# A fourth slot for test rows, and work moved and halved on VectorE, in a graph network block on eight cores

## The chip, the cores and the metric

The chip is a Trainium2 (trn2). The program runs on all 8 of its cores. The metric is the device time in microseconds of the slowest core; given times are medians over runs.

## The reference

The input is a matrix x of 2048 rows and 512 columns and an adjacency matrix adj of 2048 x 2048 whose few non-zero entries are products d_i * d_j of degree factors. Four layers follow, each `x = layernorm(x + f(x))`:

```
f0: A = D ((adj + adj.T) / 2 + I) D, D the inverse root of its row sums;  y = adj @ A @ x
f1: attention over given pairs where adj is exactly 1, the diagonal always in, applied to x
f2: 4-bit quantised x times 3-bit quantised weight, relu, quantised, then adj @ support
f3: q, k, v from x;  z = q k.T / sqrt(512) * adj, zeros become -10000;  relu(softmax(z) @ v)
```

For an adj of this structure f1 leaves only the diagonal, so it gives x back; the kernel tests the structure on the device. Three large products with the pattern of adj carry the work, and an attention over the neighbours of the core's own rows ends it.

## The kernel before

Each core owns 2 tiles of 128 rows (`OWN`), given to it in front. The code at hand is the path for a structured adj (`structured`, run with CT = 8 tiles and CHUNKS = 2): the kernel keeps the 0/1 pattern B of adj in SBUF, and the product with adj is B times scaled rows. All operands of products are pairs of fp16 tiles, a high and a low part: ScalarE writes the high one, VectorE the low one (value minus high).

The work has three stages.

First product (up to about 139 us): rows of adj stream in through three slots (`stage`, `SLOTS = 3`), VectorE turns them into B (L737), ScalarE sums them, TensorE multiplies (L1306, L1325).

Second product (139 to 262 us): for each of 16 tiles m TensorE multiplies B with v2 (L1325), VectorE sums (`summed_up`, L887), takes moments (L879, L880), GpSimd makes the reciprocal root in two steps (L464, L465), VectorE normalises and quantises (L895 to L901); TensorE turns the quantised tile (L1350), ScalarE copies the turned tile out (L572), TensorE multiplies with the weight (L1358). Beside it the structure of adj is tested: 14 units of rows, two loads each, the row of adj.T ("turned") and the row of adj ("plain"), loads 16 to 43 in SP's queue through the same slots. VectorE compares the two (`symmetric`, L829), scales the plain one (`scaled`, L836), and ScalarE squares it twice (L550, L552). A slot is free again when its row was compared (turned) or squared (plain): `slot_free`. Load n waits for the slot of load n - 3.

Third product (262 to 347 us): only for CT = 8 tiles, the own two and six chosen ones, whose rows of adj.T are gathered by GpSimd (L489) and compared with zero on VectorE (`compared`, L997) into `b_slots`; TensorE turns these (`turn_b`, L1442), ScalarE copies the turned pattern out (`turned`, L631), TensorE multiplies (`third`, L1425). Per tile VectorE sums (`x3_made`, L1062), takes moments, waits for GpSimd (L511, L512) and normalises (L1074); ScalarE writes the high part (`x3_high`, L635), VectorE the low one (`x3_low`, L1078), TensorE turns both (`turn_x`, L1463), ScalarE copies them out (`xT_out`, L639). `own_rows` (L1050) makes the own rows of adj for one tile, two instructions. Behind tile 3 TensorE makes the query (L1475), behind tile 4 the product with the key weight (L1486), behind tile 5 the scores of the first four tiles (L1510), behind tile 7 those of the last four.

End (from about 340 us): `scored` multiplies scores with the own rows (L1127) and takes their maximum with a mask (L1130); ScalarE takes exponentials (L653) and the high part (L656), VectorE the low part (`p_low`, L1143); TensorE turns the numerators (`turn_p`, L1527), VectorE copies them out (`pT_out`, L1149), TensorE weighs x3 with them (`weigh`, L1539); the weighed rows are scaled (L1224), turned again (L1597) and multiplied with the value weights (`values`, L1610); VectorE adds (L1243), takes moments (L1246) and normalises (L1249). `wv` holds the value weights: its high part is ScalarE's (L687), its low part VectorE's (L1188, the bias L1192).

The order on each engine is written out by hand: an engine runs its list in order, and every step waits on named semaphores. These few lines set the order around the change in the third product on VectorE:

```
            x3_made(0)
            for m in range(1, CT):
                x3_made(m)
                x3_low(m)
                if m == 1:
                    for t in range(OWN + 1):
                        own_rows(t)
                    bias_pair()
                if OWN <= m < CT - 1:
                    own_rows(m + 1)
                compared(m + 3)
```

Of the kernel before, what the change touches and what calls it, by code (L numbers as in the profile page):

```python
# [41 lines left out]
SLOTS = 3  # L42
MISS = 1e-11
# [22 lines left out]
VERDICT_AT = 2  # L66
CHOICE_AT = 11
# [104 lines left out]
def structured(nc, mem, a, x2_dram, rows_dram, out, flag, out_stored, CT, CHUNKS):  # L172
# [32 lines left out]
    stage = [carve(32768 + 8192 * s, [N], FP32) for s in range(SLOTS)]  # L205
    wraw = pair_b[:, T - K4:T].rearrange("p k h d -> p (k h d)").bitcast(FP32).rearrange("p (k d) -> p k d", d=D)
# [83 lines left out]

    def landed(n):

        return 16 * sum(1 if i < T else len(CHECK_UNITS[(i - T) // 2]) for i in range(n % SLOTS, n + 1, SLOTS))

    CHECK = T
# [4 lines left out]
    def slot_part(i, plain):  # L300

        u = unit_of[i]
        at = i * P if i == CHECK_UNITS[u][0] else 0
        return stage[(CHECK + 2 * u + plain) % SLOTS][:, at:at + N - i * P]

# [44 lines left out]

    UNITS = [(i, c) for i in range(OWN) for c in range(CHUNKS - 1)] + [(i, CHUNKS - 1) for i in range(OWN)]
    EARLY = OWN * (CHUNKS - 1)
    free_first, free_last = CT % 2, (CT - 1) % 2
    pT_bank, last_pv_bank, attT_bank = (2, free_first), (free_last, 3), (4, free_first, 5, free_last)
# [7 lines left out]
    with nc.Block() as block:  # L362
        @block.sync
        def _(sp):
            jump_ahead(sp)
            for n in range(LOADS):
                if n >= SLOTS:
                    for name, value in slot_free(n - SLOTS):
                        sp.wait_ge(S(name), value)
                arrived = S(f"rows_in{n % SLOTS}")  # L370
# [147 lines left out]
        def _(act):  # L518
# [140 lines left out]
            for m in range(OWN, CT):  # L659
# [63 lines left out]
        def _(dve):  # L723
# [101 lines left out]
            def symmetric(i):  # L825

                for n in (CHECK + 2 * unit_of[i], CHECK + 2 * unit_of[i] + 1):
                    dve.wait_ge(S(f"rows_in{n % SLOTS}"), landed(n))
                dve.scalar_tensor_tensor(turned_slot(i), turned_slot(i), 1.0, plain_slot(i), ALU.mult, ALU.not_equal,  # L829
                                         accum_out=asym[:, i:i + 1]).then_inc(S("asym"), 1)  # L830
# [222 lines left out]
            def x3_made(m):  # L1053
# [6 lines left out]
                if m >= OWN:  # L1060
# [73 lines left out]

            def bias_of(bias, largest):
# [9 lines left out]

            def pT_out(n):
# [7 lines left out]
            for m in range(1, CT):  # L1154
                x3_made(m)
                x3_low(m)
                if m == 1:
                    for t in range(OWN + 1):
                        own_rows(t)
                    bias_pair()  # L1160
                if OWN <= m < CT - 1:
                    own_rows(m + 1)
                compared(m + 3)
                if m == VERDICT_AT:
                    verdict()
                if m == Q_AT:
# [20 lines left out]
            dve.wait_ge(S("wv_high"), 1)  # L1187
            dve.scalar_tensor_tensor(wv[:, 1].rearrange("p a b -> p (a b)"), wv_raw.rearrange("p a b -> p (a b)"),  # L1188
                                     S64, wv[:, 0].rearrange("p a b -> p (a b)"), ALU.mult, ALU.subtract)\
                .then_inc(S("wv_low"), 1)  # L1190
            dve.wait_ge(S("bv_high"), 1)
            dve.scalar_tensor_tensor(bv[:, 1, :], bv_raw, S64, bv[:, 0, :], ALU.mult, ALU.subtract)\  # L1192
                .then_inc(S("bv_low"), 1)
            for i in range(OWN):
                scored(CHUNKS - 1, i)
# [20 lines left out]
            pT_out(EARLY + 1)  # L1216
# [21 lines left out]
            def finished(i):  # L1238
                dve.wait_ge(S("values"), i + 1)
                dve.wait_ge(S("own_x3"), i + 1)  # L1240
                dve.wait_ge(S("att_low"), i + 1)

                dve.scalar_tensor_tensor(att[i], psum[:, 6 + i, :], 0.0, h3buf[i], ALU.max, ALU.add)\  # L1243
                    .then_inc(S("h4_made"), 1)
                dve.wait_ge(S("h4_made"), i + 1)
                chained(dve.bn_stats(stats, att[i]))  # L1246
                dve.bn_aggr(mv, stats).then_inc(S("aggr"), 1)
                dve.wait_ge(S("rstd"), T + CT + i + 1)
# [11 lines left out]
            att_low(1)  # L1260
            finished(0)
            dve.wait_ge(S("good_sum"), 1)
            dve.tensor_scalar(flag[0:1, 0:1], psum[0:1, 2, 0:1], T - 0.5 / P, None, ALU.is_lt).then_inc(S("flag"), 1)
            finished(1)

        @block.tensor
        def _(pe):
# [231 lines left out]
            def scores(c, i, first, end):  # L1499

                pe.wait_ge(S("xT_made"), end)
                n = c * OWN + i
# [5 lines left out]
                for part, other in PARTS:  # L1508
                    for k in range(K4):
                        last = pe.matmul(psum[:, z_bank[i], first * P - c * CHUNK:end * P - c * CHUNK],  # L1510
# [4 lines left out]
                if end == CJ * (c + 1):  # L1515
                    last.then_inc(S("z"), 1)

            def turn_p(n):
# [10 lines left out]
                last.then_inc(S("pT_psum"), 1)  # L1529

# [16 lines left out]
            for m in range(OWN, CT):  # L1547
                third(m, range(0, 8))
                if m == OWN:
# [6 lines left out]
                    turn_x(1)  # L1556
# [57 lines left out]

            pe.wait_ge(S("wv_low"), 1)
# [9 lines left out]
            pe.wait_ge(S("pT_made"), len(UNITS))  # L1625
# [1281 lines left out]
```

## Time and profile before

| | us |
|---|---|
| three runs, median (lowest, highest) | 385.21 (384.41, 386.81) |
| the profiled execution's own time | 383.0 |
| its span on the slowest core (core 4) | 379.8 |
| spans of all cores | 376.2 to 379.8 |
| TensorE busy | 354.0 (93%) |
| VectorE busy | 273.6 (72%) |
| ScalarE busy | 168.1 (44%) |
| GpSimd busy | 69.9 (18%) |

Span means from the first to the last instruction of a core; the execution's own time has the start and the end around it too. L12 is line 12 of the kernel before. PE is TensorE, DVE VectorE, ACT ScalarE, POOL GpSimd, SP the engine whose queue issues most loads. TensorE's busy time counts pipelined matmuls, so a busy TensorE is not one at its peak.

### The profile page before, as it was taken

To read this page: it belongs to the slowest core of one execution; us is meant where nothing else is said; L and a number is where in the kernel's file an instruction comes from. 1 tells how busy PE (TensorE), PEld (TensorE's weight loads), DVE (VectorE), ACT (ScalarE), POOL (GpSimd) and SP (SyncE) were. 2 spreads that over 40 slices of the span, in tenths; PEclk is the share of its full clock that TensorE was granted. 3 is DMA by queue.
4 is the path that set the end of the run, shared out by engine and by line. 5 is a ranking of instruction groups with operands and counts; after the bars stand their busy time and mean duration, and the time that the engine had idled before them with its cause. 6 is when DMAs were issued, how large, how long until landed. Compare 5 with 4: busy or idle time off the path is not lost.

```text
span 379.8 us, 5403 instructions; the slowest of 8 cores (376.2 to 379.8 us)
## 1 busy us (share of the span) xinstructions
PE 354.0 (93%) x2022; PEld 174.0 (46%) x2022; DVE 273.6 (72%) x542; ACT 168.1 (44%) x226; POOL 69.9 (18%) x139
## 2 busy tenths in 40 slices
PE   0798999999999999999999999999999899999893
PEld 0433344444444444444444454554445656555451
DVE  0876566579988548798997777896576786457874
ACT  2466566533244603556654353422434344254440
POOL 4422322310000013020211121102144222001001
PEclk9999999999999999999999999999999999999998
DMA  6999999990025524656444304022649630000001
GB/s 193 279 307 324 344 325 318 336 334 3 0 104 195 180 83 122 224 171 229 127 118 156 131 29 140 28 84 84 194 146 284 237 140 28 3 0 2 0 3 56
DMA packets 16205, 57.54 MB, mean 151 GB/s; under 512 B 2201, under 2 KB 2993, under 8 KB 12978
## 3 DMA queue, kind: packets, MB, share of 16 engines
q1 hardware_dynamic: 12242, 45.11, 37.0%
q0 software_dynamic: 1344, 7.87, 6.2%
q10 hardware_dynamic: 2592, 4.21, 3.0%
q8 instruction: 16, 0.26, 0.3%
q14 instruction: 11, 0.09, 0.1%
HBM read 52.45 MB, written 4.73 MB: 151 GB/s over the span
## 4 chain that ended last, share of the span: by engine, by line
PE 63%; DVE 11%; ACT 9%; DMA 7%; POOL 5%; issue 4%; ACTq 0%; SPq 0%; POOLq 0%; DVEq 0%
PE psum L1325 37%; PE psum L1425 9%; ACT big L531 6%; DMA arena<-in_adj 5%; PE psum L1358 3%; DMA scal<-in_scalars 2%; POOL small L451 2%; PE psum L1306 2%; PE psum L1610 1%; PE psum L1539 1%; PE psum L1486 1%; PE psum L1475 1%; PE psum L1510 1%; DVE small L879 1%; PE psum L1442 1%
## 5 line engine op out<-in xcount | busy, mean ns | idle before, releaser
L1325 PE MATMUL psum<-big 128*128 128x512 f16 x744 | 165.4, 379 | 0.0
L1325 PEld LDWEIGHTS psum<-big 128*128 128x128 f16 x744 | 71.9, 98 | 83.1
L1425 PE MATMUL psum<-big 128*128 128x512 f16 x256 | 58.5, 379 | 0.0
L1306 PE MATMUL psum<-big 128*128 128x512 f16 x210 | 47.9, 380 | 4.1 <-DVE big L751 4.0
L1425 PEld LDWEIGHTS psum<-big 128*128 128x128 f16 x256 | 24.3, 98 | 26.0
L1306 PEld LDWEIGHTS psum<-big 128*128 128x128 f16 x210 | 19.4, 98 | 32.1 <-DVE big L751 10.7
L464 POOL TENSOR_SCALAR small<-small 128x1 f32<-128x1 f32 x16 | 9.6, 600 | 121.3 <-DVE small L880 121.3
L579 ACT ACTIVATE arena<-psum,small 128x512 f32<-128x512 f32 x16 | 11.0, 687 | 45.1 <-PE psum L1358 45.1
L531 ACT ACTIVATE big<-arena 128x2048 f32<-128x2048 f32 x15 | 28.4, 1896 | 1.5 <-DMA arena<-in_adj 1.5
L751 DVE SCALAR_TENSOR_TENSOR big<-arena,small,big 128x512 f16<-128x512 f32 x16 | 12.0, 750 | 22.7 <-ACT big L537 22.7
L543 ACT ACTIVATE big<-arena,small 128x512 f16<-128x512 f32 x16 | 11.4, 720 | 34.0 <-DVE arena L771 26.6
L550 ACT ACTIVATE arena<-arena,small 128x2048 f32<-128x2048 f32 (+15 forms) x16 | 19.1, 1192 | 13.6 <-DVE arena L836 13.5
L829 DVE SCALAR_TENSOR_TENSOR arena<-arena 128x2048 f32<-128x2048 f32 (+15 forms) x16 | 20.4, 1286 | 5.2 <-DMA arena<-in_adj 5.2
L887 DVE SCALAR_TENSOR_TENSOR arena<-psum,small,arena 128x512 f32<-128x512 f32 x16 | 12.0, 748 | 15.3 <-PE psum L1325 15.3
L537 ACT ACTIVATE big<-arena,small 128x512 f16<-128x512 f32 x16 | 11.5, 721 | 25.5 <-POOL small L452 25.5
L836 DVE SCALAR_TENSOR_TENSOR arena<-arena,small 128x2048 f32<-128x2048 f32 (+15 forms) x16 | 21.4, 1346 | 0.0
L737 DVE TENSOR_SCALAR_CACHE_REDUCE big<-arena 128x2048 f16<-128x2048 f32 (+15 forms) x16 | 20.4, 1278 | 0.0
L552 ACT ACTIVATE arena<-arena,small 128x2048 f32<-128x2048 f32 (+15 forms) x16 | 19.2, 1202 | 0.5
L583 ACT ACTIVATE big<-arena,small 128x512 f16<-128x512 f32 x16 | 11.5, 718 | 14.0 <-DVE arena L906 14.0
L1358 PE MATMUL psum<-arena,big 128*128 128x512 f16 x64 | 16.4, 379 | 1.3 <-ACT big L572 1.3
L511 POOL TENSOR_SCALAR small<-small 128x1 f32<-128x1 f32 x10 | 3.2, 315 | 78.2 <-DVE small L880 53.8
L879 DVE BATCH_NORM_STATS2 small<-arena 128x6 f32<-128x512 f32 x24 | 16.7, 694 | 0.8
(238 smaller groups left out, 460.4 us busy)
## 6 DMA issues: line engine op xcount, KB each, us to landing
arena<-in_adj SPq DMA_DIRECT2D x17, 1024.0 KB, 8.4
arena<-in_x SPq DMA_DIRECT2D x16, 256.0 KB, 8.7
x_scratch<-arena ACTq DMA_DIRECT2D x16, 256.0 KB, 4.2
arena<-row_scratch SPq DMA_DIRECT2D x1, 1024.0 KB, 11.1
arena<-in_adjT SPq DMA_DIRECT2D x1, 1024.0 KB, 11.1
big<-in_L_w SPq DMA_DIRECT2D x1, 1024.0 KB, 12.2
arena<-in_W_k SPq DMA_DIRECT2D x1, 1024.0 KB, 6.1
arena<-in_W_qT SPq DMA_DIRECT2D x1, 1024.0 KB, 6.2
```

What stands on the lines that cost most here:

```text
L531: act.activation(unread[k % 2], stage[k % SLOTS], ACT.Copy, accum_out=row_sum[:, k:k + 1])\
L550: act.activation(part, part, ACT.Square, bias=mem.minus_half).then_inc(S("squared"), 1)
L552: act.activation(part, part, ACT.Square, bias=minus_quarter, accum_out=miss[:, i:i + 1])\
L737: dve.tensor_scalar(B[:, k, k * P:N], stage[k % SLOTS][:, k * P:N], 0.0, 0.0, ALU.not_equal, ALU.add, accum_out=count[:, k:k + 1]).then_in ...
L751: dve.scalar_tensor_tensor(v1[:, k, 1, :], x[:, k, :], dz[:, k:k + 1], v1[:, k, 0, :], ALU.mult, ALU.subtract).then_inc(S("v1_low"), 1)
L829: dve.scalar_tensor_tensor(turned_slot(i), turned_slot(i), 1.0, plain_slot(i), ALU.mult, ALU.not_equal, accum_out=asym[:, i:i + 1]).then_i ...
L836: dve.scalar_tensor_tensor(plain_slot(i), plain_slot(i), r[:, i:i + 1], r_row[:, i * P:N], ALU.mult, ALU.mult, accum_out=rho_sum[:, i:i + ...
L879: chained(dve.bn_stats(stats, buf))
L1306: last = pe.matmul(psum[:, j, :], B[:, k, j * P:(j + 1) * P], v1[:, k, h, :], start=(k == 0 and h == 0), stop=(k == T - 1 and h == 1), ski ...
L1325: last = pe.matmul(psum[:, bank(s), :], B[:, k, i * P:(i + 1) * P], v[:, k, h, :], start=(k == first and h == 0), stop=(k == T - 1 and h = ...
L1358: last = pe.matmul(psum[:, 6 + m % 2, :], qT[m % 2][:, k, :], wq8[:, k, :], start=(k == 0), stop=(k == K4 - 1))
L1425: last = pe.matmul(psum[:, bank(THIRD + t), :], b_turned(t, k), v3[:, k, h, :], start=(k == 0 and h == 0), stop=(k == T - 1 and h == 1), s ...
```

## The change

Four parts. The fourth slot lies in the tiles 10 to 13 of `pair_a`, which hold v1 in the first product and v3 late in the second; load 24 is the first in it, and from there on load n waits for the slot of load n - 4. In the third product `x3_low(0)`, `own_rows` and `compared` change their place in VectorE's order, and `turn_x(1)` on TensorE. The value weights are prepared in tile 4 (ScalarE) and tile 5 (VectorE) and no longer behind tile 7. At the end the last scores are worked on in two parts (384 and 128 columns), the last numerators are turned, copied and weighed by high and low part, and the values of the second row tile are made in two halves of 256 columns, each in a PSUM bank of its own.

```diff
+SPARE_FROM, SPARE_TILES = 8, (10, 14)
+VALUES_AT = 5
...
+    stage.append(pair_a[:, SPARE_TILES[0]:SPARE_TILES[1]].rearrange("p k h d -> p (k h d)").bitcast(FP32))
...
+    SPARE = CHECK + SPARE_FROM
+    def slot(n):
+        if n < SPARE:
+            return n % SLOTS
+        if n == SPARE:
+            return SLOTS
+        return slot(n - SLOTS - 1)
+    def slot_before(n):
+        return n - SLOTS if n < SPARE else n - SLOTS - 1
...
-                if n >= SLOTS:
-                    for name, value in slot_free(n - SLOTS):
+                if n == SPARE:
+                    sp.wait_ge(S("p1_done"), T)
+                elif n >= SLOTS:
+                    for name, value in slot_free(slot_before(n)):
                         sp.wait_ge(S(name), value)
...
-                if m == CT - 1:
+                if m == VALUES_AT - 1:
                     act.wait_ge(S("wv_in"), 16)
...
                     .then_inc(S("h3_made"), 1)
+                if m == 1:
+                    x3_low(0)
                 moments(h, "h3_made", m)
                 if m == 0:
                     compared(OWN + 1)
-                if m == 1:
-                    x3_low(0)
+                elif m == 1:
+                    own_rows(0)
+                else:
+                    compared(m + 2)
                 if m == CT - 1:
                     for n in range(2, EARLY):
                         pT_out(n)
+                    scored_first(0)
                 dve.wait_ge(S("rstd"), T + m + 1)
...
                 x3_made(m)
+                if m == 1:
+                    own_rows(1)
                 x3_low(m)
-                if m == 1:
-                    for t in range(OWN + 1):
-                        own_rows(t)
+                if m < CT - 1:
+                    own_rows(m + 1)
+                if m == OWN:
                     bias_pair()
-                if OWN <= m < CT - 1:
-                    own_rows(m + 1)
-                compared(m + 3)
                 if m == VERDICT_AT:
                     verdict()
+                if m == VALUES_AT:
+                    value_weights_low()
...
+            for i in range(1, OWN):
+                scored_first(i)
             for i in range(OWN):
-                scored(CHUNKS - 1, i)
+                scored_end(i)
                 bias_of(bias_last[:, i:i + 1], tops[:, CHUNKS * i + CHUNKS - 1:CHUNKS * (i + 1)])
...
             p_low(EARLY)
+            pT_half_out(EARLY, 0)
+            pT_half_out(EARLY, 1)
...
-            pT_out(EARLY)
             p_low(EARLY + 1)
...
-            pT_out(EARLY + 1)
+            pT_half_out(EARLY + 1, 0)
+            pT_half_out(EARLY + 1, 1)
...
+            summed_whole(0)
+            summed_half(1, 0)
             finished(0)
...
+            summed_half(1, 1)
             finished(1)
...
-                third(m, range(0, 8))
+                third(m, range(0, 4))
+                if m == OWN + 1:
+                    turn_x(1)
+                third(m, range(4, 8))
...
                     turn_b(m + 1, 1)
-                    turn_x(1)
...
-            turn_p(EARLY)
+            turn_p_half(EARLY, 0)
+            turn_p_half(EARLY, 1)
             pe.wait_ge(S("h3_made"), CT)
-            weigh(EARLY, 0)
-            turn_p(EARLY + 1)
-            weigh(EARLY, 1)
             pe.wait_ge(S("xT_made"), CT)
-            weigh(EARLY + 1)
+            weigh_last(EARLY, 0)
+            turn_p_half(EARLY + 1, 0)
+            weigh_last(EARLY, 1)
+            turn_p_half(EARLY + 1, 1)
+            weigh_last(EARLY + 1, 0)
+            weigh_last(EARLY + 1, 1)
...
-            values(1, PARTS)
+            last_values(1)
```

`scored_first` and `scored_end` are `scored` for the columns of tiles 4 to 6 and of tile 7, the latter with one more small instruction that takes the larger maximum; the scores of tile 7 go to banks of their own. `turn_p_half`, `pT_half_out` and `weigh_last` do for one part of a pair what `turn_p`, `pT_out` and `weigh` do for both: 4 turns, a copy of 512 columns, 8 matmuls (high) or 4 (low). `last_values` is `values` over two halves of 256 columns, and `summed_half` the sum and the moments of one half.

## Rows read from the trace of the kernel before

**Rows 1.** Who TensorE waited for, core 4: total, times, longest (us)
```profile
PE psum L1463 <- DVE arena L1078: 2.0, 2, 1.2
PE psum L1358 <- ACT big L572: 1.3, 1, 1.3
PE psum L1539 <- DVE big L1149: 0.9, 1, 0.9
PE psum L1527 <- DVE big L1143: 0.8, 1, 0.8
```
**Rows 2.** Busy time by engine in the second product, core 7 (window, PE first)
```profile
139.00:262.00 123.00, 123.00 (x715) 58.85 (x713) 102.67 (x220) 55.64 (x82) 22.62 (x35) 1.00 0.39 127
```
**Rows 3.** Span and granted clock of two cores
```profile
core 4: 379.8 us, clock 0.995
...
core 7: 379.0 us, clock 0.998
```
**Rows 4.** Timeline, second product, core 4: start, length, what, [idle before]
```profile
150.07 0.33 SPq L381 DMA_DIRECT2D arena<-in_adjT  x1
150.44 0.43 SPq L379 DMA_DIRECT2D arena<-in_adj  x1
...
158.22 1.62 DVE L829 SCALAR_TENSOR_TENSOR arena<-arena 128x1408 f32<-128x1408 f32 x1 [2.58 <-DMA arena<-in_adj]
...
162.17 1.04 PE L1358 MATMUL psum<-arena,big 128*128 128x512 f16 x4 [1.27 <-ACT big L572]
```
**Rows 5.** DMA issues, the turned row of unit 5: KB, us to landing
```profile
arena<-in_adjT SPq DMA_DIRECT2D x1, 704.0 KB, 5.1
```
**Rows 6.** Timeline, third product, tiles 0 to 3, core 4
```profile
280.43 1.19 DVE L997 TENSOR_SCALAR arena<-arena 128x2048 f16<-128x2048 f32 x1
280.60 1.10 POOL L511 TENSOR_SCALAR small<-small 128x1 f32<-128x1 f32 x1 [4.44 <-DVE small L880]
...
284.47 0.66 DVE L1078 TENSOR_TENSOR arena<-arena 128x512 f16<-128x512 f32 x1
285.18 0.62 PE L1463 MATMUL psum<-ident,arena 128*128 128x128 f16 x8 [0.80 <-DVE arena L1078]
...
287.28 1.02 ACT L631 ACTIVATE big<-psum 128x1024 f16<-128x1024 f16 x1
...
288.02 1.66 DVE L1050 SCALAR_TENSOR_TENSOR arena<-big,small,arena 128x128 f32<-128x128 f16 x6
...
288.71 1.46 PE L1425 MATMUL psum<-big 128*128 128x512 f16 x6
```
**Rows 7.** Timeline of GpSimd at tile 7, core 4
```profile
349.85 0.22 POOL L511 TENSOR_SCALAR small<-small 128x1 f32<-128x1 f32 x1 [7.58 <-DVE small L880]
350.15 0.57 POOL L512 TENSOR_TENSOR small<-small 128x1 f32<-128x1 f32 x1
```
**Rows 8.** Groups by line, shapes apart: busy us, mean ns, idle before
```profile
L1188 DVE SCALAR_TENSOR_TENSOR big<-big 128x2048 f16<-128x2048 f32 x1 | 2.3, 2283 | 0.0
...
L1192 DVE SCALAR_TENSOR_TENSOR big<-big 1x512 f16<-1x512 f32 x1 | 0.7, 673 | 0.0
...
L1475 PE MATMUL psum<-big,arena 128*128 128x256 f16 x48 | 5.4, 272 | 0.0
```
**Rows 9.** Timeline of VectorE, the sum of tile 6, core 4
```profile
339.53 0.75 DVE L1062 SCALAR_TENSOR_TENSOR arena<-psum,small,arena 128x512 f32<-128x512 f32 x1 [3.75 <-PE psum L1425]
```
**Rows 10.** Timeline, the end, core 4
```profile
357.11 0.72 ACT L653 ACTIVATE arena<-arena,small 128x512 f32<-128x512 f32 x1 [2.66 <-DVE small L1136]
...
359.36 0.62 PE L1527 MATMUL psum<-ident,big 128*128 128x128 f16 x8 [0.76 <-DVE big L1143]
...
360.86 1.45 PE L1539 MATMUL psum<-arena,big 128*128 128x512 f16 x6 [0.88 <-DVE big L1149]
...
374.16 0.69 DVE L1243 SCALAR_TENSOR_TENSOR big<-psum,arena 128x512 f32<-128x512 f32 x1 [0.26 <-PE psum L1610]
...
376.86 0.55 DVE L1249 TENSOR_SCALAR big<-big,small 128x512 f32<-128x512 f32 x1 [1.07 <-POOL small L512]
```

More of the change, by code:

```diff
@@ L289, in structured @@
     good_rows, top_good = wstats[:, T + 1:T + 2], wstats[:, T + 2:T + 4]
+    CHECK = T
+    SPARE = CHECK + SPARE_FROM
[7 more added lines that the diff above has]
+        return n - SLOTS if n < SPARE else n - SLOTS - 1
     def landed(n):
-        return 16 * sum(1 if i < T else len(CHECK_UNITS[(i - T) // 2]) for i in range(n % SLOTS, n + 1, SLOTS))
-    CHECK = T
+        return 16 * sum(1 if i < T else len(CHECK_UNITS[(i - T) // 2]) for i in range(n + 1) if slot(i) == slot(n))
     LOADS = CHECK + 2 * len(CHECK_UNITS)
@@ L303, in slot_part @@
         at = i * P if i == CHECK_UNITS[u][0] else 0
-        return stage[(CHECK + 2 * u + plain) % SLOTS][:, at:at + N - i * P]
+        return stage[slot(CHECK + 2 * u + plain)][:, at:at + N - i * P]
     def turned_slot(i):
@@ L348, in structured, with z_part_bank @@
     z_bank = (4, 5)
+    def z_part_bank(end):
+        return last_pv_bank if end == CT else z_bank
     UNITS = [(i, c) for i in range(OWN) for c in range(CHUNKS - 1)] + [(i, CHUNKS - 1) for i in range(OWN)]
@@ L366, in _ @@
             for n in range(LOADS):
[L367 to L368 removed]
+                if n == SPARE:
+                    sp.wait_ge(S("p1_done"), T)
+                elif n >= SLOTS:
+                    for name, value in slot_free(slot_before(n)):
                         sp.wait_ge(S(name), value)
[L370 removed]
+                arrived = S(f"rows_in{slot(n)}")
                 if n < T:
@@ L827, in symmetric @@
                 for n in (CHECK + 2 * unit_of[i], CHECK + 2 * unit_of[i] + 1):
-                    dve.wait_ge(S(f"rows_in{n % SLOTS}"), landed(n))
+                    dve.wait_ge(S(f"rows_in{slot(n)}"), landed(n))
                 dve.scalar_tensor_tensor(turned_slot(i), turned_slot(i), 1.0, plain_slot(i), ALU.mult, ALU.not_equal,
@@ L1144, in p_low, with pT_half_out @@
                     .then_inc(S("p_low"), 1)
+            def pT_half_out(n, h):
+                i, c = UNITS[n]
+                dve.wait_ge(S("pT_half_psum"), 2 * (n - EARLY) + h + 1)
+                dve.tensor_copy(pT[i][:, h, CJ * c:CJ * (c + 1), :].rearrange("p j c -> p (j c)"),
+                                mem.bank16(pT_half_bank[n - EARLY][h])[:, 0:CJ, :].rearrange("p j c -> p (j c)"))\
+                    .then_inc(S("pT_half"), 1)
             def pT_out(n):
@@ L1501, in scores @@
                 pe.wait_ge(S("xT_made"), end)
+                if end == CT:
+                    pe.wait_ge(S("h3_made"), CT)
                 n = c * OWN + i
@@ L1509, in scores @@
                     for k in range(K4):
-                        last = pe.matmul(psum[:, z_bank[i], first * P - c * CHUNK:end * P - c * CHUNK],
+                        last = pe.matmul(psum[:, z_part_bank(end)[i], first * P - c * CHUNK:end * P - c * CHUNK],
                                          t_pair[:, part, k, i * P:(i + 1) * P],
@@ L1514, in scores @@
                                          skip_group_check=True)
-                if end == CJ * (c + 1):
-                    last.then_inc(S("z"), 1)
+                last.then_inc(S("z" if end == CJ * (c + 1) else "z_first"), 1)
             def turn_p(n):
@@ L1529, in turn_p, with turn_p_half, weigh_last @@
                 last.then_inc(S("pT_psum"), 1)
+            def turn_p_half(n, h):
+                i, c = UNITS[n]
+                pe.wait_ge(S(("p_high", "p_low")[h]), n + 1)
+                if n == EARLY and h == 0:
+                    pe.wait_ge(S("pT_made"), EARLY)
+                if n == EARLY + 1 and h == 0:
+                    pe.wait_ge(S("scored_parts"), 2 * OWN)
+                for j in range(CJ):
+                    last = pe.transpose(mem.bank16(pT_half_bank[n - EARLY][h])[:, j, :],
+                                        p_pair[i][:, h, (CJ * c + j) * P:(CJ * c + j + 1) * P], ident[:])
+                last.then_inc(S("pT_half_psum"), 1)
+            def weigh_last(n, part):
+                i, c = UNITS[n]
+                pe.wait_ge(S("pT_half"), 2 * (n - EARLY) + part + 1)
+                for j in range(CJ * c, CJ * (c + 1)):
+                    for other in range(2 - part):
+                        last = pe.matmul(psum[:, last_pv_bank[i], :], pT[i][:, part, j, :], x3[:, j, other, :],
+                                         start=(part == other == 0 and j == CT - CJ), stop=(part == 1 and j == CT - 1),
+                                         skip_group_check=True)
+                if part:
+                    last.then_inc(S("pv"), 1)
             def weigh(n, half=None):
@@ L1613, in values, with last_values @@
                     last.then_inc(S("values"), 1)
+            def last_values(i):
+                for b, bank_of in enumerate((6 + i, last_pv_bank[i])):
+                    half = slice(D // 2 * b, D // 2 * (b + 1))
+                    for h in range(2):
+                        pe.matmul(psum[:, bank_of, half], ones[0:1, :], bv[:, h, half], start=(h == 0), stop=False,
+                                  skip_group_check=True)
+                    for part, other in PARTS:
+                        pe.wait_ge(S("attT"), 2 * i + part + 1)
+                        for k in range(K4):
+                            last = pe.matmul(psum[:, bank_of, half], attT[i][:, part * K4 + k, :], wv[:, other, k, half],
+                                             start=False, stop=((part, k) == (1, K4 - 1)), skip_group_check=True)
+                    last.then_inc(S("values"), 1)
             pe.wait_ge(S("wv_low"), 1)
```

59 lines of the change are left out of this document (48 added, 11 removed).

## The prediction, made before the changed kernel was run

> **What bounds the kernel now.** I read first who waited for whom on TensorE, on the slowest core. TensorE hardly waits behind the first product: by [rows 1] it waits 1.3 us for a turned test row (L1358), 2.0 us for turns of the third product's result (L1463), 0.8 us and 0.9 us around the last numerators (L1527, L1539), 5.0 us in all. So the change can win these waits, and what lies behind the last matmul, and little else; it shortens no product. Then I asked whether all cores have these waits. They don't: in the second product core 7 is busy for all of 123.00 us [rows 2], and it is only 0.8 us shorter than core 4, 379.0 against 379.8 us [rows 3]. The waits for L1463, L1527 and L1539 stand on all eight cores with nearly the same length.
>
> Tiles and units are counted from 0; times are positions in this execution. Its own time is 383.0 us, that is 3.2 us around the span; the median of the three runs is 385.2 us, 2.2 us above it. The sum is made against 383.0 and then taken off the median.
>
> **The fourth slot.** The wait stands in [rows 4]: both test rows of unit 5 are asked for at 150.07 and 150.44 us, because the one waits for ScalarE's second square of the row three loads before and the other for VectorE's compare just ahead. VectorE then stands 2.58 us at L829, and TensorE 1.27 us at L1358, since the turned copy that it needs is made behind that. With the spare slot every load waits for a buffer four loads back, not three: the load of 150.07 leaves a tile sooner, behind the compare of the tile before, and the load of 150.44 becomes the first to leave at 150.07 (it now waits for the square that the other waited for). The load that was first took 5.1 us for the same size [rows 5], so it lands at 155.2 and VectorE, free at 155.64, finds it there: 1.27 us go on core 4. The spare's first load waits, at the head of SP's queue, for the end of the first product; that is one tile's products (32 matmuls, 6.9 us) ahead of the second product's first sum, and the loads behind it are wanted only after that sum, so nothing in the queue becomes late. Bounds: 0 if the loads land as late as they did, 1.4 us on the core with the longest wait. But core 7 has nothing to win, and it becomes the slowest: I take 0.8 us, the difference in [rows 3].
>
> **The third product.** Two waits, 0.80 us at 285.18 in tile 2 and, by the total, 1.2 us in tile 3 [rows 1, 6].
> First wait. The low half of tile 0 (L1078) starts at 284.47 because it stands behind the moments of tile 1. Moved ahead of them (0.83 us from start to its start) it begins at 283.65 and is done at 284.35. TensorE is there at 284.38: the 0.80 us go.
> What is late next. Tile 3's first product needs the transposes that ScalarE copies at 287.28 for 1.02 us [rows 6], and that copy stands in ScalarE's order behind the high half of tile 1, which waits for the normalisation, which waits for GpSimd. This chain is not made shorter. The moments of tile 1 even end 0.65 us later, which GpSimd doesn't feel, as its gathers kept it until then; and two own-row instructions (0.28 us each, six in 1.66 us) now run in GpSimd's window.
> What such a neighbour does is in [rows 6]: a compare of 1.19 us at 280.43 holds GpSimd's first step to 1.10 us, where the same step alone takes 0.22 us [rows 7]. So a compare in this window costs 0.88 us of delay, two own rows 0 to 0.28 us; I take 0.28. Tile 3's products then start at 288.64 instead of 288.71 [rows 6]: 0.8 us saved, 0.45 us of turn moved away, and nearly all of it given back as a wait of 1.2 us for ScalarE's copy.
> Second wait. From 288.64 TensorE does 32 matmuls (6.9 us) and four groups of turns (0.45 us each), 8.7 us, if nothing is late, so the query product starts at 297.35. Before it came at 298.33: 288.71, the same 32 matmuls, three groups of turns and the wait of 1.2 us, 9.6 us in all. 0.98 us are won. It is nearly late: tile 2's sum now comes at 288.85 (its products end at 287.1, and the six own rows are no longer in front of it in one piece), its moments end at 290.5, the compare delays the normalisation to 292.44, ScalarE and the low half end at 294.36, and TensorE wants it at 294.73. Spare 0.4 us. The compare itself ends at 291.65 and is wanted at 292.55. Bounds for this stage 0.3 us (the low half half a microsecond later than TensorE and the first wait back) to 1.3 us (own rows don't hold GpSimd); I take 1.0.
> Counted in the same way, tiles 3 to 5 have over 3 us of room at their turns. The value weights are the exception: 2.28 us and their bias 0.67, with overlap 2.81, [rows 8] go into tile 5, with 0.88 us from its compare. VectorE stood 3.75 us there [rows 9], so 0.06 us are left. They cost nothing as long as that holds; each microsecond beyond comes out at the end, as VectorE's order is the path in the two last tiles. ScalarE's casts of these weights move to tile 4, into the room just named, at no cost; where the weights stood before, behind the last low half, they ended as the last scores came, so that their going wins nothing by itself.
>
> **The last scores, turns and values.** Before the last normalisation VectorE now scores three quarters of the first row tile. The step that multiplies has one operand in PSUM and 384 columns (0.6 us), the one that reduces 0.55 us; they end at 351.0, while GpSimd ends at 350.72 [rows 7]: 0.3 us late if they don't disturb each other, 0.75 if GpSimd's second step runs only behind them, 0.2 at best. I take 0.35, near the undisturbed row. TensorE turned that tile without a wait before ([rows 1] have two for L1463, both earlier), but I count nothing for spare time there and let it wait 0.3 us.
> The Trainium skill, page "SBUF — State Buffer", section "Who interferes with whom", says that a VectorE instruction with two SBUF inputs and a GpSimd instruction that reads SBUF exclude each other, and the one that started first keeps the ports to its end. By it the reduction would wait for GpSimd's second step until 350.72, the delay would be 0.6 us and the whole saving 0.25 us less; no row shows this pair.
> What it buys: the last 128 columns arrive at about 355.6, the 0.3 us included, and take four short steps (0.3 us for a product of 128 columns, as an own row has, 0.35 for the reduction, 0.2 each for the two small ones) instead of two long ones and a small one. The first exponential starts at about 356.75 instead of 357.11 [rows 10]; exponential and copy (1.47 us as before) end at 358.2, ahead of the end of the early weighing, 358.6 before [rows 10] and 358.9 now. So the high turns need no wait (0.76 us gone); behind the low turns (0.22 us) one half copy of 0.4 us is left of 0.88. The last weighing starts at 359.65 instead of 360.86 [rows 10]: 1.2 us. Its 24 matmuls and the turns between run through, as each half copy is ready before its turn. The attended tile's low half comes at 365.7, 0.25 us after TensorE asks: 1.0 us are left. At the end 24 matmuls of 256 columns cost what 12 of 512 do (48 in 5.4 us [rows 8]), and VectorE's two steps behind the last matmul, 0.72 us each [rows 10], halve to about 0.45 us: 0.55 us, and 0.15 us as the attended waits shift. Sum 1.7 us; bounds 0.7 us (the waits come back in the half copies) to 2.1 us.
>
> **Sum.** 0.8 + 1.0 + 1.7 = 3.5 us: 383.0 becomes 379.5, and the median 385.2 becomes 381.7 us, 0.9% less.
>
> **Rivals.**
> Slower: GpSimd is held out by VectorE. Place: the four tiles with a compare in the window, the own rows and the last scores. Price 4 x 0.88 + 0.28 + 0.75 = 4.55 us against 0.8 + 1.3 + 1.9 = 4.0 without any hold: 385.8 us. If the compared row too comes late for its turns, another 4 x 0.88: 389.3. It decides where TensorE's spare at the turn of x falls below 0.88 us; for the hold speaks [rows 6], against the price that only tile 2 has a spare that small (0.4 us).
> The same section of the Trainium skill's "SBUF — State Buffer" counts a tensor_scalar between SBUF tiles among the forms that can shut GpSimd out; by it each compare pays the full price, and the trace agrees at 280.60 with 1.10 us.
> The slot is hidden anyway: the slowest core has no wait at L1358, or the core that takes over is as long as core 4: 382.5 us. For it speaks [rows 2], against it that the profiled slowest core has the wait.
> The end gives 0.7 us only, as the new half copies each make a wait: 382.7 us.
> Everything pays: 1.3 us from the slot (the slowest core had it), 1.3 and 2.1 us: 380.5 us.
>
> **How the numbers follow.** Forecast 0.42, everything pays 0.24, slot hidden 0.15, poor end 0.13, slower 0.06. About 1%, 3.85 us, is what a measurement of this kernel tells from no change, and the forecast lies 0.35 us inside it. Over 1% faster: nearly all of "everything pays", and something under half of the forecast, together 0.41. Over 1% slower needs the second price of the first rival, 0.03. Within 1%: 0.56. The range goes from 380.0 (everything pays) to 384.0 (slot hidden and poor end together, 383.5), each with 0.5 us for the median of a few runs.
>
> **What would show it.** Right: L829 waits under 0.5 us and L1358 not at all; L1463 waits once, under 0.4 us, the other wait now stands at tile 3's products (L1425) behind ScalarE's L631 with about 1 us; GpSimd's L511 takes over 1 us in tiles 2 to 5; L1527 has no wait; the end of the last matmul to the last normalisation is 0.5 us shorter. Wrong: a wait of TensorE at the turn of tile 2 or 6, VectorE late for tile 6's sum, or a wait in front of each half of the last weighing.

## The result, and the profile after

The changed kernel takes 380.78 us (median of four runs, 379.73 to 381.26); the kernel before took 385.26 us beside it (384.41 to 386.81). The ratio is 0.988, 95% interval 0.9846 to 0.9914: 1.2% faster. The forecast was 381.7 us, the range 380.0 to 384.0. The result lies inside, but nearer to the rival "everything pays" (380.5 us) than to the forecast. The profiled execution took 379.73 us, 3.3 us below that of before (383.0); its slowest core is core 3.

Who TensorE waited for on core 3 (total, times, longest; the wait at the program's start is left out):

```profile
PE psum L1398 <- DVE big L775: 3.4, 5, 1.7
PE psum L1517 <- ACT big L655: 0.8, 1, 0.8
PE psum L1642 <- DVE big L1215: 0.2, 1, 0.2
```

L1398 is the first product, which the change does not touch. Behind it 5.0 us of waits [rows 1] have become 1.1 us. The wait for the turned test row (L1358, now L1450) is gone; both waits at L1463 (now L1555) are gone and one of 0.85 us stands at tile 3's products (L1517), behind ScalarE's copy; L1527 (now L1632) has no wait. In the second product this core is now busy without a gap, as core 7 was in [rows 2] (in that profile core 5 was too):

```profile
139.00:262.00 123.00, 123.00 (x714) 58.92 (x713) 102.52 (x219) 55.55 (x82) 22.64 (x35) 1.00 0.41 122
```

Waits can move, so I cut each core's timeline at landmarks that all kernels have. "First part" runs from TensorE's last wait in the first product to the third product's first matmul; "third" from there to the query; "scores" from the query to the last scores; "numerators" to the last weighing; "weigh, values" to the last matmul's end; "tail" to the last normalisation. In us, worked out from the timelines:

| | first part | third | scores | numerators | weigh, values | tail |
|---|---|---|---|---|---|---|
| before, core 7 | 187.27 | 35.94 | 56.19 | 6.33 | 13.26 | 2.75 |
| before, core 4 | 188.72 | 35.94 | 56.18 | 6.35 | 13.26 | 2.74 |
| after, core 3 | 187.27 | 34.77 | 56.40 | 4.93 | 13.70 | 2.23 |

Scores to tail agree on all eight cores to 0.02 us, the third product of most cores to 0.1. The first part takes 187.27 to 188.85 us before, 187.27 on six cores of eight after, and at most 187.66. What the table leaves out is the way to that last wait: it comes at 71.0 to 74.3 us before and at 70.3 to 74.4 us after, depending on the core. That spread, which the change does not touch, makes most of the difference between the cores' spans.

Rows that answer to [rows 4 and 5], the slot, core 3 (timeline: start, length, what, idle before):

```profile
150.82 0.33 SPq L403 DMA_DIRECT2D arena<-in_adj  x1
151.19 0.43 SPq L405 DMA_DIRECT2D big<-in_adjT  x1
...
157.33 1.63 DVE L853 SCALAR_TENSOR_TENSOR arena<-arena 128x1408 f32<-128x1408 f32 x1 [1.20 <-DMA arena<-in_adj]
```

Unit 5's plain row is now the first of its pair to leave, as predicted, but VectorE, free at 156.13, stands 1.20 us for it. From issue to landing the same row takes (DMA issues; cores 4, 3 and 5 in this order, KB and us):

```profile
arena<-in_adj SPq DMA_DIRECT2D x1, 704.0 KB, 4.9
...
arena<-in_adj SPq DMA_DIRECT2D x1, 704.0 KB, 6.4
...
arena<-in_adj SPq DMA_DIRECT2D x1, 704.0 KB, 7.0
```

On core 4, from which the prediction had its 5.1 us, that price holds. Over the eight cores it runs from 4.9 to 7.0 us (6.2 to 7.8 before, when the row left second). VectorE waits 0 to 1.79 us for it, and TensorE, one step further, on one core only, 0.22 us.

Rows that answer to [rows 6 and 7], third product and last scores, and to [rows 9 and 10], the sum of tile 6 and the end (timeline, core 3, chosen rows):

```profile
283.69 0.62 PE L1555 MATMUL psum<-ident,arena 128*128 128x128 f16 x8
284.54 0.28 POOL L535 TENSOR_SCALAR small<-small 128x1 f32<-128x1 f32 x1
...
286.62 1.92 ACT L655 ACTIVATE big<-psum 128x1024 f16<-128x1024 f16 x2
287.77 1.89 PE L1517 MATMUL psum<-big 128*128 128x512 f16 x8 [0.85 <-ACT big L655]
289.50 1.21 DVE L1021 TENSOR_SCALAR big<-big 128x2048 f16<-128x2048 f32 x1
289.67 1.12 POOL L535 TENSOR_SCALAR small<-small 128x1 f32<-128x1 f32 x1 [1.39 <-DVE small L904]
...
337.67 0.75 DVE L1086 SCALAR_TENSOR_TENSOR arena<-psum,small,arena 128x512 f32<-128x512 f32 x1
...
348.29 0.57 POOL L536 TENSOR_TENSOR small<-small 128x1 f32<-128x1 f32 x1
348.52 0.56 DVE L1173 CUSTOM_DVE_ANT_0 arena<-arena 128x384 f32<-128x384 f32 x1
349.12 0.55 DVE L1103 TENSOR_SCALAR arena<-arena,small 128x512 f32<-128x512 f32 x1
...
357.79 1.89 PE L1642 MATMUL psum<-arena,big 128*128 128x512 f16 x8 [0.23 <-DVE big L1215]
363.41 0.81 PE L1719 MATMUL psum<-ident,big 128*128 128x128 f16 x8
...
370.00 1.49 PE L1747 MATMUL psum<-big 128*128 128x256 f16 x12
371.52 0.42 DVE L1328 SCALAR_TENSOR_TENSOR big<-psum,arena 128x256 f32<-128x256 f32 x1 [0.24 <-PE psum L1747]
...
373.72 0.55 DVE L1338 TENSOR_SCALAR big<-big,small 128x512 f32<-128x512 f32 x1 [1.07 <-POOL small L536]
```

Read from the top: the own rows hardly hold GpSimd's step (0.28 us, 0.22 alone); a compare does (1.12 us at 289.67), and no turn is late for it. Tile 6's sum starts at 337.67 with no idle time in front; TensorE's products for it end at about 337.63 (eight matmuls of 1.89 us from 335.74), so VectorE is just not late. The last normalisation of the loop (349.12) starts 0.23 us behind the end of GpSimd's step, 348.86 plus its usual gap of 0.03: the partial scores delay it by that much.

### The profile page after: what moved, and what is told of

Its sections match the earlier page's. It is cut to its first block, busy times and chain, and to the rows that moved or that the text cites. A ratio compares the mean times of both kernels' runs of the same rounds, so it can differ in the third digit from the quotient of the medians.

```text
span 376.7 us, 5444 instructions; the slowest of 8 cores (372.8 to 376.7 us)
## 1 busy us (share of the span) xinstructions
PE 355.4 (94%) x2036; PEld 175.9 (47%) x2036; DVE 275.0 (73%) x554; ACT 168.1 (45%) x226; POOL 74.4 (20%) x139
## 4 chain that ended last, share of the span: by engine, by line
PE 76%; ACT 7%; DMA 5%; POOL 5%; issue 3%; DVE 3%; ACTq 0%; POOLq 0%; DVEq 0%; SPq 0%
PE psum L1417 43%; PE psum L1517 13%; ACT big L555 6%; PE psum L1450 4%; DMA arena<-in_adj 3%; PE psum L1604 3%; DMA scal<-in_scalars 2%; POOL small L475 2%; PE psum L1398 2%; PE psum L1642 1%; PE psum L1567 1%; PE psum L1578 1%; PE psum L1656 1%; PE psum L1534 1%; PE psum L1442 1%
## 5 line engine op out<-in xcount | busy, mean ns | idle before, releaser
L1517 PE MATMUL psum<-big 128*128 128x512 f16 x256 | 58.7, 379 | 0.8 <-ACT big L655 0.8
L1398 PE MATMUL psum<-big 128*128 128x512 f16 x210 | 47.9, 380 | 3.7 <-DVE big L775 3.4
L1517 PEld LDWEIGHTS psum<-big 128*128 128x128 f16 x256 | 24.2, 98 | 26.7 <-issue 1.0
L1398 PEld LDWEIGHTS psum<-big 128*128 128x128 f16 x210 | 19.4, 98 | 31.7 <-DVE big L775 10.2
L488 POOL TENSOR_SCALAR small<-small 128x1 f32<-128x1 f32 x16 | 10.0, 627 | 119.2 <-DVE small L904 119.2
L535 POOL TENSOR_SCALAR small<-small 128x1 f32<-128x1 f32 x10 | 6.7, 672 | 72.2 <-DVE small L904 49.1
L1450 PE MATMUL psum<-arena,big 128*128 128x512 f16 x64 | 16.4, 379 | 0.0
L853 DVE SCALAR_TENSOR_TENSOR arena<-arena 128x2048 f32<-128x2048 f32 (+9 forms) x10 | 13.9, 1396 | 2.5 <-DMA arena<-in_adj 2.5
```

What stands on the lines that cost most here:

```text
L1398: last = pe.matmul(psum[:, j, :], B[:, k, j * P:(j + 1) * P], v1[:, k, h, :], start=(k == 0 and h == 0), stop=(k == T - 1 and h == 1), ski ...
L1450: last = pe.matmul(psum[:, 6 + m % 2, :], qT[m % 2][:, k, :], wq8[:, k, :], start=(k == 0), stop=(k == K4 - 1))
L1517: last = pe.matmul(psum[:, bank(THIRD + t), :], b_turned(t, k), v3[:, k, h, :], start=(k == 0 and h == 0), stop=(k == T - 1 and h == 1), s ...
```

## The experiments

Line numbers in rows are those of each kernel; the named operations are the same.

**One part at a time.** The first four kernels ran beside each other. The slot alone is the kernel before with the new `slot` functions:

```diff
+SPARE_FROM, SPARE_TILES = 8, (10, 14)
...
-                    for name, value in slot_free(n - SLOTS):
+                if n == SPARE:
+                    sp.wait_ge(S("p1_done"), T)
+                elif n >= SLOTS:
+                    for name, value in slot_free(slot_before(n)):
```

> The kernel before with the fourth slot alone. Theory (each part pays by itself, by the changed kernel's trace): on a core that waited at L1358 the way from the last wait of the first product to the third product's first matmul falls by up to 1.45 us (188.7 to 187.3 us), on a core that did not wait by nothing; the time falls by 0.8 to 1.4 us, ratio 0.996 to 0.998. VectorE's wait for the plain row of unit 5 is not gone, it stays at 1 to 1.8 us, as the next turned row is loaded beside it. Rival A (the core that takes over is as long): under 0.4 us. Rival B (the slot is worth more in most executions than in the profiled one, and is what made the median fall by 4.5 us where the profiles differ by 3.3): 2 us or more.

Measured: 383.34 us, ratio 0.9938 (0.9912 to 0.9964). That is 2.4 us (1.4 to 3.4), three times the 0.8 us forecast, and what rival B of the expectation had. Core 0, timeline:

```profile
150.22 0.33 SPq L397 DMA_DIRECT2D arena<-in_adj  x1
150.59 0.43 SPq L399 DMA_DIRECT2D big<-in_adjT  x1
...
156.92 1.62 DVE L847 SCALAR_TENSOR_TENSOR arena<-arena 128x1408 f32<-128x1408 f32 x1 [1.39 <-DMA arena<-in_adj]
...
160.88 1.03 PE L1376 MATMUL psum<-arena,big 128*128 128x512 f16 x4
```

VectorE is late by 1.39 us and the product with the weight starts without a wait all the same. The first part takes 187.27 us on seven cores and 187.64 on one. Over the compared runs the slowest core's span falls by 2.0 us (382.2 to 380.2), the mean of the eight cores by 1.2 (380.05 to 378.81), and the slowest core's lead over the mean shrinks from 2.24 to 1.39. The profile of before, where the runner-up lay only 0.2 us (core 1, 379.6) and the waitless core 7 0.8 us under the slowest, did not stand for its other executions: its mean over the cores is 378.0 us.

How much of the 2.4 us do the profiles show? In the three without the slot (before and the next two kernels) the slowest core waits 1.27, 1.08 and 1.75 us for its test row. If every core's first part took 187.27 us, the slowest span would fall by 0.8, 1.2 and 0.7 us, the mean of the cores by 0.8 to 0.9 (an estimate from spans and first parts). The rest is in executions that left no trace, and its cause is open.

The slot kernel also shows a cost that neither the prediction nor the expectation has. Its third product takes 35.94 to 36.64 us, against 35.94 to 36.14 before, since on three cores VectorE waits 0.94 to 1.29 us for the first row that GpSimd gathers. Core 3, the slowest, timeline:

```profile
281.10 1.24 DVE L1015 TENSOR_SCALAR arena<-arena 128x2048 f16<-128x2048 f32 x1 [1.29 <-DMA arena<-in_adjT,arena]
...
285.03 0.62 PE L1481 MATMUL psum<-ident,arena 128*128 128x128 f16 x8 [1.35 <-DVE arena L1096]
```

TensorE's wait at the turn of x, 0.80 us before [rows 6], is 1.35 us here.

The third product's order alone:

```diff
+                if m == 1:
+                    x3_low(0)
                 moments(h, "h3_made", m)
...
+                if m == OWN + 1:
+                    turn_x(1)
...
-                    turn_x(1)
```

> The kernel before with the new order of the third product alone (low half of tile 0 ahead of the moments, own rows and compares in or behind the normalisation's wait, the turn of tile 1 inside tile 3). Theory: the third product's start to the query falls from 35.94 to 34.8 us, one wait of TensorE of 0.85 us at tile 3 behind ScalarE's copy stays, later stages are unchanged; the time falls by 1.2 us, ratio 0.997. GpSimd's first step takes 1.1 us in tiles 2 to 5. Rival (GpSimd held out costs more than the order wins): no gain or a loss, TensorE waits at turns of tiles 2 to 5.

Measured: 384.19 us, ratio 0.9976 (0.9955 to 0.9997); the third product takes 34.77 to 34.83 us on seven cores and 34.65 on one, 1.17 less than before. TensorE's waits, core 3:

```profile
PE psum L1361 <- ACT big L572: 1.4, 1, 1.4
PE psum L1542 <- DVE big L1153: 0.9, 1, 0.9
PE psum L1428 <- ACT big L631: 0.8, 1, 0.8
PE psum L1530 <- DVE big L1147: 0.8, 1, 0.8
```

The old waits for the test row and at the end stand, both waits at the turn of x are gone, and the new one behind ScalarE's copy (L1428) is 0.8 us.

The end alone (with the value weights in their new places) is the changed kernel without the slot and with the old order:

```diff
-SPARE_FROM, SPARE_TILES = 8, (10, 14)
+SPARE_FROM, SPARE_TILES = 1000, (10, 14)
...
```

> The kernel before with the work on the last scores, turns and values alone, the value weights in tiles 4 and 5 with it. Theory: from the query to the last scores +0.2 us, from there to the last weighing -1.4, from there to the last matmul +0.45, behind it -0.5: 1.25 us less, ratio 0.997. Without the compares in the normalisation's wait VectorE has about 0.9 us more room ahead of tile 6. Rival (the waits only move): under 0.5 us.

Measured: ratio 0.9977 (0.994 to 1.0014), which by itself tells nothing. The stages do: scores 56.40, numerators 4.92, weighing and values 13.70, tail 2.24 us, as in the whole change. TensorE's waits, core 3:

```profile
PE psum L1552 <- DVE arena L1103: 2.0, 2, 1.2
PE psum L1447 <- ACT big L596: 1.7, 1, 1.7
PE psum L1639 <- DVE big L1211: 0.2, 1, 0.2
```

The changed kernel once more:

> The changed kernel once more, beside its parts on the same chip. Theory: 0.988 to 0.991; the three parts sum to it within 0.5 us. Rival (parts help each other): it is over 1 us faster than the sum of the parts.

Measured: 380.99 us, ratio 0.9891 (0.9862 to 0.992). The parts sum to 0.62 + 0.24 + 0.23 = 1.09%, and the whole is 1.09%. Each of the four intervals reaches 0.2 to 0.4% to either side, so this says only that nothing large is paid twice or lost between the parts.

**Whose wait is left in the third product?** ScalarE's copy for tile 3, moved ahead of tile 1's high half:

```diff
                 if m == OWN:
-                    x3_high(1)
                     turned(m + 1, 0)
+                    x3_high(1)
```

> The changed kernel with one change of ScalarE's order: the first copy of tile 3's turned pattern goes ahead of the high half of tile 1. Theory: the wait of 0.85 us in front of tile 3's products stands only because of that order and goes; but the low half of tile 2 is VectorE's and comes no sooner, so that TensorE then waits about 0.4 us at the turn of tile 2: third product's start to query 34.3 us instead of 34.8. Rival (the copy itself is late, from the turn): the wait stays at 0.85 us and 34.8 us.

Measured: the third product takes 34.48 to 34.67 us, 0.2 to 0.3 less. The wait of 0.85 us is gone and one of 0.35 has come at the turn of tile 2 (core 3):

```profile
PE psum L1555 <- DVE arena L1107: 0.4, 1, 0.4
PE psum L1642 <- DVE big L1215: 0.2, 1, 0.2
```

A further 0.17 us, too short for this list, stands in front of a turn of tile 4's pattern, so about 0.3 of the 0.85 us are won. The order on ScalarE made the wait, and little lies behind it: tile 2's low half is next, as the prediction had said of its small spare.

**Is GpSimd's hold a cost?** The compares moved out of GpSimd's window, behind the normalisation:

```diff
-                else:
-                    compared(m + 2)
                 dve.wait_ge(S("rstd"), T + m + 1)
...
+                if m > 1:
+                    compared(m + 2)
```

> The changed kernel with the compares of tiles 2 to 5 behind the normalisation instead of in GpSimd's window. Theory: GpSimd's first step falls from 1.1 to 0.22 us and the normalisation comes 0.88 us sooner, and that wins nothing, as TensorE did not wait for it; tile 4's compared row now comes about 0.7 us late for its turn, so third product's start to query is 35.4 us instead of 34.8. Rival (the hold of GpSimd is on the path): 34.0 us or less, 0.8 us or more won.

Measured: the third product takes 35.43 to 35.59 us, 0.66 to 0.8 more. Core 0, timeline:

```profile
285.89 0.22 POOL L535 TENSOR_SCALAR small<-small 128x1 f32<-128x1 f32 x1 [1.39 <-DVE small L904]
...
287.26 1.22 DVE L1021 TENSOR_SCALAR big<-big 128x2048 f16<-128x2048 f32 x1
...
288.54 0.62 PE L1534 MATMUL psum<-ident,big 128*128 128x128 f16 x8 [0.48 <-DVE big L1021]
```

GpSimd's step is back to 0.22 us, and now the compared row is late for its own turn. The run takes the hold away and makes the compare late at once, so it prices the late compare. That the hold of 0.9 us costs nothing is seen on core 3 of the changed kernel, where TensorE has no wait at these turns (L1555): it fits into TensorE's spare. So neither price of the slower rival, 0.88 us per tile for the hold and as much again for the late row, came out.

**What if the value weights don't fit?** They stand in tile 5 with 0.06 us to spare by the prediction. One tile later:

```diff
-VALUES_AT = 5
+VALUES_AT = 6
```

> The changed kernel with the value weights' preparation one tile later (ScalarE in tile 5, VectorE in tile 6). Theory: VectorE stands nearly 2.9 us ahead of tile 6's sum, and every microsecond added in tile 6 comes out at the end, as its order is the path there: query to last scores 59.0 us instead of 56.4 (2.6 to 2.8 us more). Rival (TensorE's work hides it): within 0.5 us of 56.4.

Measured: 382.28 us in its one run; scores take 59.03 us on five cores and 60.52 to 60.64 on three. TensorE stands 2.22 us at the turn of the first numerators on both kinds. Windows of 3.5 us from about the end of that wait, core 3 and core 0 (busy PE, PEld, DVE, ACT, POOL; then granted clock, DMA share, GB/s):

```profile
344.70:348.20 3.50, 3.41 (x21) 2.04 (x22) 2.72 (x7) 0.00 (x0) 0.00 (x0) 0.57 0.02 5
...
343.00:346.50 3.50, 3.39 (x29) 2.19 (x30) 3.40 (x8) 0.00 (x0) 0.00 (x0) 1.00 0.02 5
```

So a VectorE job of 3 us that misses its gap costs 2.6 us, and on three cores 1.5 us more, as the granted clock came down to near its lower level (1.2 of 2.4 GHz) behind the wait. Why the same wait brought it down on three cores and not on five is open.

**Do halved values pay?** The second row tile's values whole again:

```diff
-            summed_half(1, 0)
...
-            summed_half(1, 1)
+            summed_whole(1)
...
-            last_values(1)
+            values(1, PARTS)
```

> The changed kernel with the last row tile's values and sum whole again, as before. Theory: halving costs TensorE 0.25 us (twelve more matmuls and two more bias rows) and wins VectorE 0.5 us behind the last matmul: the last weighing to the last matmul 13.45 us instead of 13.70, from there to the last normalisation 2.75 instead of 2.24, in all 0.25 us more. Rival (what TensorE lost stands elsewhere, in the turns by halves): 13.70 us stays.

Measured: weighing and values 13.45 us on all cores instead of 13.70, tail 2.86 instead of 2.24. Core 6, timeline:

```profile
366.86 2.76 PE L1731 MATMUL psum<-big 128*128 128x512 f16 x12
...
369.77 0.69 DVE L1316 SCALAR_TENSOR_TENSOR big<-psum,arena 128x512 f32<-128x512 f32 x1 [0.27 <-PE psum L1731]
370.49 0.70 DVE L1319 BATCH_NORM_STATS2 small<-big 128x6 f32<-128x512 f32 x1
...
372.48 0.55 DVE L1338 TENSOR_SCALAR big<-big,small 128x512 f32<-128x512 f32 x1 [1.07 <-POOL small L536]
```

Halving gives VectorE 0.62 us and takes 0.25 from TensorE: 0.37 us net.

**Three moves on top.** The swap on ScalarE, the first tile's partial scores behind tile 7's low half, and the bias of the first values between the two turns ahead of them:

```diff
-                    scored_first(0)
                 dve.wait_ge(S("rstd"), T + m + 1)
...
-            for i in range(1, OWN):
+            for i in range(OWN):
                 scored_first(i)
...
+            value_bias(0)
```

> The changed kernel with three moves: ScalarE copies tile 3's first turned half ahead of the low halves of tile 2 (seen alone in e5_act_swap: 0.27 us less from the third product to the query), the first tile's partial scores stand behind tile 7's low halves on VectorE (theory: they alone make the scores start 0.22 us later in the changed kernel, so from the query to the scores 56.2 us instead of 56.40), and the bias matmuls of the first half of the values stand between the two turns of the first test rows (theory: the copy of the first turned half, for which the last weighing waits 0.23 us, is then covered, and the last weighing to the last matmul takes 13.5 us instead of 13.70). All cores end some 0.7 us under the changed kernel; ratio to before 0.987. The rival: the partial scores were not the cause, or are late for the last weighing at their new place: from the query to the scores stays at 56.4, or the last normalisation moves, and the ratio stays at 0.989.

Measured: 380.01 us, ratio 0.9867 (0.9843 to 0.9891). That interval overlaps the changed kernel's, so what the moves give is read from the stages, not from the time. The stages come out as expected: third 34.48 to 34.49 us on three cores, scores 56.18, weighing and values 13.50; the whole cut is 298.60 us instead of 299.30 where no load is late. One reason in the expectation was misplaced: the wait of 0.23 us ahead of the last weighing is still there. What went is a gap inside the eight turns at L1719, which take 0.81 us above and 0.61 before; now the bias runs in it (core 6, timeline):

```profile
280.35 1.47 DVE L1021 TENSOR_SCALAR arena<-arena 128x2048 f16<-128x2048 f32 x1 [1.90 <-DMA arena<-in_adjT,arena]
...
362.94 0.39 PE L1718 MATMUL psum<-ident,big 128*128 128x128 f16 x4
363.26 0.60 PE L1724 MATMUL psum<-big,arena 1*128 1x512 f16 x2
363.79 0.40 PE L1718 MATMUL psum<-ident,big 128*128 128x128 f16 x4
364.02 1.89 PE L1732 MATMUL psum<-big 128*128 128x512 f16 x8
```

The first row shows what decides this execution's slowest core: core 6 waits 1.90 us for the first gathered row and loses 1.39 us at the turn of x. That core is 1.1 us longer than any other (376.0 against 374.9 us). Such waits do not need the three moves: the changed kernel has them with 0.41 and 0.77 us, the slot alone with up to 1.29 us.

## Why the prediction was right and where it was wrong

**The slot: mechanism right on TensorE, the size wrong, one step wrong, one cost not seen.** The load order and the wait gone on TensorE came as said. First, "I take 0.8 us, the difference in" [rows 3]: the gain of a metric over eight cores was capped by the runner-up of one execution. Measured alone it is 2.4 us (1.4 to 3.4). The profiles do not explain all of it: the wait runs from 0 to 1.75 us over the cores of the three profiles without the slot, and taking it off would shorten their slowest spans by 0.7 to 1.2 us. What the executions without a trace have beyond that is open. Second, the row "lands at 155.2 and VectorE, free at 155.64, finds it there": that was one load on one core, and over the cores it takes up to 7.0 us. VectorE still waits up to 1.79 us, so the sign "L829 waits under 0.5 us" failed. TensorE was freed because it wants the result one step later and has spare time there. Third, "so nothing in the queue becomes late" was said of SP's queue, and the gathered rows of the third product were not looked at. With the slot VectorE waits for the first of them on 20 of 64 cores in eight profiles (up to 1.90 us), without it on 2 of 24 cores in three (0.30 and 0.45 us). Why is open.

**The third product: right, 0.2 us too small.** 1.17 us against 1.0. The own rows were priced at 0.28 us of hold on GpSimd; they cost 0.06 (0.28 us for a step that takes 0.22). That is 0.22 of the 0.35 us by which the new wait came out shorter (0.85 instead of 1.2 us); the rest was not traced. The compares hold GpSimd as predicted and cost nothing, and the value weights fit with almost no spare, as said; the late version of both was run (0.66 and 2.6 us).

**The end: 1.26 us instead of 1.7.** The last weighing starts 1.20 us sooner net (1.42 in the numerators, 0.22 later scores), the predicted step of 1.21. That it fits so well is partly luck: the scores were to come 0.3 us later, and the wait of 0.23 us in front of the last weighing (357.79) was not to be there. The wait for the attended low half is there with 0.2 us, against 0.25; it lies inside the eight turns at 363.41, which take 0.81 us where they took 0.61. The tail gives 0.51, against 0.55. The failed step is "24 matmuls of 256 columns cost what 12 of 512 do", priced from the query's 48 in 5.4 us: they cost 0.15 us more (2.91 against 2.76), and each half also needs its own two bias matmuls, which the sum left out (0.32 us per half against 0.54 in one, 0.10 us more). That is the 0.25 us by which the last matmul came later than said. The further 0.15 us of shift did not appear.

**The hold at the last scores.** GpSimd's second step ran from 348.29 to 348.86, the reduction of 384 columns from 348.52 to 349.08, at 0.57 and 0.56 us, each its undisturbed length; the normalisation was 0.23 us late, and the moved partial scores gave 0.22 us back. The rule of the Trainium skill's "SBUF — State Buffer", "Who interferes with whom", that GpSimd's and such a VectorE step shut each other out, would have made it 0.6 us; these rows do not show it, and the other seven cores have the same two lengths. For the compare the same section's rule agrees with 1.12 against 0.22 us.

**The sum.** 2.4 us for the slot (measured alone), 1.17 and 1.26 us from the stages are 4.8 us; the two runs of the whole change gave 4.2 us (by its ratio) and 4.5 us (by the medians). The difference lies within the slot's interval. The forecast of 3.5 us was too small because the slot's term was too small by more than the end's was too large; that these errors have opposite signs brought the total nearer, which is luck. The rival "everything pays" is nearest in number, but its terms (1.3, 1.3 and 2.1 us) are not what was measured.

## What to carry to other kernels

Where the metric is the slowest of several cores and a wait comes and goes between cores, one profile's runner-up was no bound on what its removal gave (0.8 against 2.4 us): look at how the wait is spread over all cores, and measure the part by itself. A landing time, too, is to be read on all cores, as its spread (here 2 us) is what the buffer has to cover. A job that is put into an engine's last gap is worth working out one tile later as well: here the same 3 us cost nothing in one place and 2.6 to 4.2 us in the next.

## What the runs showed of the hardware

The clock of TensorE fell behind a stall of 2.22 us on three cores (0.57 of full speed over the next 3.5 us) and held on five others with the same stall. A VectorE compare of 2048 columns stretched a one-column GpSimd step from 0.22 to 1.10 us, while two own-row steps of 128 columns stretched it to 0.28 us. The reduction of 384 columns with two SBUF inputs, begun 0.23 us after GpSimd's second step, left that at its 0.57 us and took its own 0.56 us. The same 704 KB row, issued at the same point of the program, took 4.9 to 7.0 us to land on the eight cores. Of each two neighbouring cores (0 and 1, 2 and 3, and so on) one had 4.9 to 5.2 us and the other, the one with the longer span, 6.1 to 7.0 us. In 43 of the 44 such pairs of all eleven profiles the core with the longer span also had the longer landing; what makes the difference was not tried.
